# The expert stage of a graph layer on one core: two blocks first, three blocks last

**Trace summary.** How to read it: one execution, slowest core, us unless ns; L and a number is a source line. 1 busy time by engine, 2 the same in 40 slices (tenths; PEclk the granted TensorE clock), 3 DMA queues, 4 the chain that set the end, 5 groups by cost and what they waited for, 6 DMA issues and landing times.

```text
span 2588.8 us, 37451 instructions
## 1 busy us (share of the span) xinstructions
PE 2130.3 (82%) x10197; PEld 1612.4 (62%) x10198; DVE 1368.6 (53%) x3284; ACT 1042.2 (40%) x1622; POOL 1391.3 (54%) x1356
## 2 busy tenths in 40 slices
PE   0001886899999996599989999899999999999998
PEld 0000554566666664477777777787777777777777
DVE  9997774223233233355555555455555555555555
ACT  5433654242332422144343434343534444443446
POOL 4994777710002005665757575757575756666550
PEclk9999998899999997799999999999999999999999
DMA  3001342122122203333333332333333323333360
GB/s 106 0 0 34 109 125 77 31 85 64 66 97 81 81 25 92 94 95 90 104 86 102 92 103 84 102 90 102 86 103 91 102 85 96 94 86 102 93 68 11
DMA packets 138294, 209.41 MB, mean 81 GB/s; under 512 B 47548, under 2 KB 101168, under 8 KB 138032
## 3 DMA queue, kind: packets, MB, share of 16 engines
q0 software_dynamic: 55840, 133.15, 19.5%
q10 hardware_dynamic: 57228, 66.83, 8.0%
q1 hardware_dynamic: 25092, 7.73, 1.3%
HBM read 177.88 MB, written 29.21 MB: 80 GB/s over the span
## 4 chain that ended last, share of the span: by engine, by line
PE 55%; DVE 15%; issue 10%; ACT 8%; POOL 7%; DMA 3%; DVEq 1%; ACTq 1%; POOLq 0%; SPq 0%
PE ps L892 14%; POOL ring L362 7%; PE ps L847 7%; PE ps L839 7%; PE ps L922 4%; PE ps L924 3%; PE ps L923 3%; ACT h_h L667 3%; DMA ring<-xn_rows,gather_idx 2%; PE ps L948 2%; PE ps L821 2%; PE ps L949 2%; PE ps L950 2%; DVE wts L1142 2%; ACT whole L666 2%
## 5 line engine op out<-in xcount | busy, mean ns | idle before, releaser
L362 POOL DMA_INDIRECT ring<-xn_rows,gather_idx x1008 | 1000.0, 992 | 979.0 <-PE ps L892 408.1
L666 ACT ACTIVATE whole<-ps,bn_t,bn_s 128x512 f32<-128x512 f32 (+1 forms) x416 | 319.9, 769 | 810.5 <-PE ps L924 690.6
L892 PE MATMUL ps<-ring,select 128*128 x2000 | 505.6, 404 | 115.2 <-SPq L421 60.9
L892 PEld LDWEIGHTS ps<-ring,select 128*128 128x128 f32 x2000 | 372.2, 197 | 230.2 <-issue 177.2
L1328 DVE TENSOR_SCALAR select<-iota,row_of,recs 128x128 f32<-128x128 f32 x1000 | 300.3, 358 | 246.9 <-PE ps L892 172.7
L1374 DVE TENSOR_TENSOR h_l<-whole,h_h 128x512 fp32r<-128x512 f32 (+1 forms) x416 | 272.1, 672 | 203.2 <-ACT h_h L667 202.5
L667 ACT ACTIVATE h_h<-ps,bn_t,bn_s 128x512 fp32r<-128x512 f32 (+1 forms) x416 | 317.3, 763 | 0.0
L345 POOL DMA_INDIRECT edge_table<-units,adr x233 | 225.2, 967 | 102.9 <-issue 77.0
L1367 DVE SCALAR_TENSOR_TENSOR x<-ps,rt,x 128x256 f32<-128x256 f32 x392 | 163.2, 477 | 161.0 <-PE ps L950 161.0
L948 PE MATMUL ps<-ew_h,h_h 128*128 128x256 f32 x784 | 231.5, 295 | 4.6 <-DVE x L1367 4.6
L949 PE MATMUL ps<-ew_l,h_h 128*128 128x256 f32 x784 | 220.6, 281 | 0.0
(11 more groups left out here) (217 smaller groups left out, 3063.2 us busy)
## 6 DMA issues: line engine op xcount, KB each, us to landing
ring<-xn_rows,gather_idx POOLq DMA_INDIRECT x1008
xa<-in_x ACTq DMA_DIRECT2D x26, 512.0 KB, 3.6
xn_rows<-xa_n ACTq DMA_DIRECT2D x13, 512.0 KB, 3.0
xmid<-xmT ACTq DMA_DIRECT2D x13, 512.0 KB, 3.0
xmT<-xmid ACTq DMA_DIRECT2D x13, 512.0 KB, 5.9
xa_n<-xn_rows ACTq DMA_DIRECT2D x13, 512.0 KB, 6.4
cx<-xm_rows ACTq DMA_DIRECT2D x13, 512.0 KB, 4.8
xm_rows<-xa ACTq DMA_DIRECT2D x12, 512.0 KB, 3.4
```

The source lines that it names most:

```text
L362: pool.indirect_dma_start(ring[:, j, :], None, xn_rows, bass.IndirectOffsetOnAxis(ap=gather_idx[:, half, j % HALF:j % HALF + 1], axis=0),) ...
L666: nc.scalar.activation(whole[:, half, 0:w], src_, func, **k)
L892: mm(ps[:, 6, 0:D], select[:, t, :], ring[:, bass.ds((q % (RING // GT)) * GT + t, 1), :], start=False, stop=False).then_inc(tiles_used, 1)
```

**Timings so far.**

| what | value |
|---|---|
| median of 3 runs | 2594.06 us (2592.14 to 2597.83) |
| the profiled execution | 2590.68 us, span 2588.8 us |
| mean granted TensorE clock | 0.972 |
| TensorE busy, all of the span | 2130.3 us (82%) |
| VectorE busy | 1368.6 us (53%) |
| ScalarE busy | 1042.2 us (40%) |
| GpSimd busy | 1391.3 us (54%) |
| first and last block read, expert stage (L1337) | 997.9 and 2524.0 us |

**Task.**

```python
xn = _layernorm(x, axis=-1)
x = x + _L0_gnn_ref(xn, edge_weight, src, dst) + _L0_mix_ref(xn[None], ...)[0]
x = x + _L0_ffn_ref(_layernorm(x, axis=-1)[None], ...)[0]
...
def _L0_gnn_ref(x, values, row, col):
    msgs = values[:, None] * x[col]
    return jax.ops.segment_sum(msgs, row, num_segments=N_NODES)
...
def _L0_ffn_ref(x, Wr, br, W1, b1, ...):
    feat = jnp.mean(x, axis=0)
    w = jax.nn.softmax(feat @ Wr + br, axis=-1)
    h = jnp.einsum('bfd,edh->bfeh', x, W1) + b1
    h = jax.nn.relu(_bn(h, g1, be1, m1, v1))
    h = jnp.einsum('bfeh,ehk->bfek', h, W2) + b2
    h = jax.nn.relu(_bn(h, g2, be2, m2, v2))
    y = jnp.einsum('bfeh,ehd->bfed', h, Wo) + bo
    return jnp.einsum('bfed,fe->bfd', y, w)
```

**Modification.** The number of blocks is now 49 instead of 52. The first chunk of the expert stage has two blocks (`LEAD`), eleven chunks have four and the last has three (`TAIL_C`). A chunk's experts run at its own width: 256 rows in the first, 512 in the next eleven, 384 in the last. While the first chunk's experts run, four blocks are summed; while the twelfth's run, three. The weights' split, which VectorE did in four parts behind the first four blocks, is done in two parts behind the first two. The zeroing of the rows behind block 48 of `xm_rows` and the waits for it are gone. The loop over chunks runs five times two chunks instead of six times two; the first step and the one before the last are written out. The output of the last chunk is stored in two transfers.

```diff
@@ -41,7 +41,11 @@
 
 EC = -(-E // P)
 LAST_EC = E - (P - 1) * EC
-BLOCKS = CHUNKS * CT
+BLOCKS = TILES
+LEAD = 2
+TAIL_C = TILES - LEAD - (CHUNKS - 2) * CT
+C_LOOPED = (CHUNKS - 3) // 2
+assert LEAD * P >= MIN_W and 0 < TAIL_C <= CT and CHUNKS - 3 == 2 * C_LOOPED
 UNIT = 4
 FILLERS = UNIT - 1
 LIVE = EC + FILLERS * TILES
@@ -285,9 +289,27 @@
                     step(it * 2 + b, b, it)
             last(FULL, 0, FULL // 2)
 
+        def c_ahead(eng, first, step, last):
+
+            first()
+            step(0, 0, LEAD, CT)
+            with eng.Fori(0, C_LOOPED) as it:
+                for q in (0, 1):
+                    step(it * 2 + (1 + q), 1 - q, CT, CT)
+            step(CHUNKS - 2, (CHUNKS - 2) % 2, CT, TAIL_C)
+            last(CHUNKS - 1, (CHUNKS - 1) % 2, TAIL_C)
+
+        def block_no(i, k):
+
+            return k if isinstance(i, int) and i == 0 else i * CT + (LEAD - CT + k)
+
+        def c_rows(a, i, nt):
+
+            return a[bass.ds(block_no(i, 0) * P, nt * P), :].rearrange("(t p) d -> p t d", p=P)
+
         def half_block(eng, i, k, half):
 
-            a, z = (eng.value_load(group_i[0:1, bass.ds(i * CT + k + q, 1)], min_val=0, max_val=MAX_GROUPS) for q in (0, 1))
+            a, z = (eng.value_load(group_i[0:1, bass.ds(block_no(i, k) + q, 1)], min_val=0, max_val=MAX_GROUPS) for q in (0, 1))
             middle = (a + z) // 2
             return (a, middle) if half == 0 else (middle, z)
 
@@ -335,7 +357,7 @@
                         pool.wait_ge(step_added, k - 1)
                     nc.gpsimd.tensor_tensor(place[:, :], place[:, :], step[(k - 1) % 2][:, :], ALU.add).then_inc(step_added, 1)
 
-            pool.wait_ge(zeroed, 16 * 5)
+            pool.wait_ge(zeroed, 16 * 4)
             pool.wait_ge(adr_ready, 1)
             pool.wait_ge(units_ready, 2)
             for j in range(UNITS):
@@ -402,8 +424,6 @@
             quarter = TT * 2 // 4
             for q in range(4):
                 sp.dma_start(tab[:, q * quarter:(q + 1) * quarter], zeros[:, 0:quarter]).then_inc(zeroed, 16)
-            sp.dma_start(xm_rows[TILES * P:ROWS, :].rearrange("(p r) d -> p (r d)", p=P),
-                         zeros[:, 0:(ROWS // P - TILES) * D]).then_inc(zeroed, 16)
 
             for half in (0, 1):
...
@@ -699,32 +718,33 @@
                     relu(i, 1, e, w)
 
             def c_first():
-                c_sqrt(0)
-                x2_evac(0, first=True)
-                r_exps(0, 0)
-                relu(0, 0, 0, CW)
-
-            def c_step(i, b, it):
+                c_sqrt(0, LEAD)
+                x2_evac(0, LEAD * P, first=True)
+                r_exps(0, 0, LEAD)
+                relu(0, 0, 0, LEAD * P)
+
+            def c_step(i, b, nt, nt_next):
                 act.wait_ge(x1_ready, i + 1)
-                act.dma_start(cx[:, :, :], x_rows(xm_rows, i + 1)).then_inc(cx_in, 16)
+                act.dma_start(cx[:, 0:nt_next, :], c_rows(xm_rows, i + 1, nt_next)).then_inc(cx_in, 16)
 
                 def next_input():
-                    x2_evac(i + 1)
-                    r_exps(i + 1, 1 - b)
-
-                experts(i, b, CT, lambda: c_sqrt(i + 1), next_input)
-                relu(i + 1, 0, 0, CW)
+                    x2_evac(i + 1, nt_next * P)
+                    r_exps(i + 1, 1 - b, nt_next)
+
+                experts(i, b, nt, lambda: c_sqrt(i + 1, nt_next), next_input)
+                relu(i + 1, 0, 0, nt_next * P)
                 act.wait_ge(y_added, (i + 1) * (EXP + 1) + 1)
-                act.dma_start(x_rows(out, i), x1[b][:, :, :]).then_inc(out_stored[b], 16)
-
-            def c_last(i, b, it):
-                experts(i, b, TAIL_T)
+                act.dma_start(c_rows(out, i, nt), x1[b][:, 0:nt, :]).then_inc(out_stored[b], 16)
+
+            def c_last(i, b, nt):
+                experts(i, b, nt)
                 act.wait_ge(y_added, (i + 1) * (EXP + 1) + 1)
-                act.dma_start(out[FULL * CW:N, :], x1[b][0:TAIL_ROWS, 0, :]).then_inc(out_stored[b], 16)
-
-            ahead(act, c_first, c_step, c_last)
-            for b in (0, 1):
-                act.wait_ge(out_stored[b], 16 * (FULL // 2 + 2 - b))
+                act.dma_start(c_rows(out, i, nt - 1), x1[b][:, 0:nt - 1, :]).then_inc(out_stored[b], 16)
+                act.dma_start(out[(TILES - 1) * P:N, :], x1[b][0:TAIL_ROWS, nt - 1, :]).then_inc(out_stored[b], 16)
+
+            c_ahead(act, c_first, c_step, c_last)
+            act.wait_ge(out_stored[0], 16 * (CHUNKS // 2 + 3))
+            act.wait_ge(out_stored[1], 16 * (CHUNKS // 2 + 1))
 
 
         @block.tensor
...
@@ -976,35 +996,35 @@
                             ins = mm(tile(4, j), wT[:, j * P:(j + 1) * P], ebo_s[:, :], start=True, stop=True)
                         ins.then_inc(bias_ps, 1)
                     else:
-                        if next_input and e == EXP - 1:
-                            router(i + 1)
+                        if next_nt and e == EXP - 1:
+                            router(i + 1, next_nt)
                         third(i, e - 1, nt)
 
             def c_first():
-                for k in range(CT):
+                for k in range(LEAD):
                     block_sum(0, k, 0)
                     block_sum(0, k, 1)
-                turn_x2(0)
-                router(0)
+                turn_x2(0, LEAD)
+                router(0, LEAD)
                 pe.wait_ge(ew_split, EW // 2)
                 pe.wait_ge(bn_ready, 2)
-                first(0, 0, CW)
-
-            def c_step(i, b, it):
+                first(0, 0, LEAD * P)
+
+            def c_step(i, b, nt, nt_next):
                 def between(e, w_):
-                    if (e, w_) in HALF_AT:
+                    if (e, w_) in HALF_AT[0:2 * nt_next]:
                         n_ = HALF_AT.index((e, w_))
                         block_sum(i + 1, n_ // 2, n_ % 2)
 
-                experts(i, b, CT, between, next_input=True)
-                first(i + 1, 0, CW)
-                third(i, EXP - 1, CT)
-
-            def c_last(i, b, it):
-                experts(i, b, TAIL_T)
-                third(i, EXP - 1, TAIL_T)
-
-            ahead(pe, c_first, c_step, c_last)
+                experts(i, b, nt, between, nt_next)
+                first(i + 1, 0, nt_next * P)
+                third(i, EXP - 1, nt)
+
+            def c_last(i, b, nt):
+                experts(i, b, nt)
+                third(i, EXP - 1, nt)
+
+            c_ahead(pe, c_first, c_step, c_last)
 
 
         @block.vector
...
@@ -1384,63 +1404,64 @@
 
             start = here["base"] + here["n"]
             here["base"], here["n"] = start, 0
-            for k in range(CT):
+            for k in range(LEAD):
                 block(0, k, 0)
                 block(0, k, 1)
-                block_rows(0, k, 0, 16)
-                for c in range(k * EW // CT, (k + 1) * EW // CT, 2):
+                block_rows(0, k, 0)
+                for c in range(k * EW // LEAD, (k + 1) * EW // LEAD, 2):
                     v.wait_ge(ew_high, c // 2 + 1)
                     V.tensor_tensor(ew_l[:, c:c + 2, :].bitcast(F32R), ew_l[:, c:c + 2, :], ew_h[:, c:c + 2, :].bitcast(F32),
                                     ALU.subtract).then_inc(ew_split, 1)
-            x2_norm(0, 0)
-            low_x2(0)
-            shares(0, 0)
-            low_layer(0, 1, 0, CW)
+            x2_norm(0, 0, LEAD)
+            low_x2(0, LEAD * P)
+            shares(0, 0, LEAD)
+            low_layer(0, 1, 0, LEAD * P)
             PER_C = here["n"]
             loop0 = start + PER_C
 
-            def c_step(i, b, it):
+            def c_step(i, b, nt, nt_next):
                 here["base"], here["n"] = loop0 + i * PER_C, 0
+                w, w_next = nt * P, nt_next * P
 
                 def between(e, w_):
-                    if (e, w_) in HALF_AT:
+                    if (e, w_) in HALF_AT[0:2 * nt_next]:
                         n_ = HALF_AT.index((e, w_))
                         block(i + 1, n_ // 2, n_ % 2)
                         if n_ % 2:
-                            block_rows(i + 1, n_ // 2, 1 - b, 16 * (it + 1 + b))
+                            block_rows(i + 1, n_ // 2, 1 - b)
 
                 for e in range(EXP):
                     between(e, 0)
                     if e + 1 < EXP:
-                        low_layer(i, 1, e + 1, CW)
+                        low_layer(i, 1, e + 1, w)
                     between(e, 1)
                     if e == NORM_AT:
-                        x2_norm(i + 1, 1 - b)
+                        x2_norm(i + 1, 1 - b, nt_next)
                     if e == EXP - 1:
-                        low_x2(i + 1)
-                        shares(i + 1, 1 - b)
-                    low_layer(i, 2, e, CW)
+                        low_x2(i + 1, w_next)
+                        shares(i + 1, 1 - b, nt_next)
+                    low_layer(i, 2, e, w)
                     if e == 0:
-                        add_offsets(i, b, CT)
+                        add_offsets(i, b, nt)
```

(84 more changed lines are left out.)

**Outcome.** Change in run time: -1.6%.

The changed kernel takes 2553.43 us (median of 4 runs, 2551.86 to 2559.06) against 2595.49 us of the kernel before in the same runs: ratio of the means 0.9843, 95% interval 0.9823 to 0.9863. The prediction was 2556 us. Its profiled execution has a span of 2549.6 us, 39.2 us less than before.

What follows compares the result with a forecast made beforehand. The gather was to bound the lead and first step, TensorE the steady steps. Terms 1046 + 96 + 4 + 1235 + 114 + 56 gave 2551 us of span, against 2588.8; predicted time 2556 us, range 2544 to 2572.

Steps and rivals of the forecast that it cites:

- The blocks without rows: Three empty blocks at the end, no longer summed: dropping them was to give back a few tenths of a microsecond each.
- The next to last step: Step before the tail: from 95.3 us with one block summed to three blocks, at 9.4 us each, 114 us.
- The lead: Opening stretch of sums alone, paced by the gather: two blocks fewer save 51 us; first step starts near 1046 us.
- The first step: First chunk's experts beside four sums: the gather binds, 80 us plus 16 us behind the last sum, 96 us.
- The steady steps: Ten steps between the first ones and the next to last, set by TensorE: unchanged at 123.5 us each, 1235 us.
- a ring less full: Step following the first finds fewer gathered tiles waiting in the ring: 4 us added.
- The tail: Last chunk's experts alone: 56 us at width 384 with three blocks, against 37.8 us at width 256.
- The feared slower way: Gather-bound first step keeps the granted clock at 0.9: four steps 13 us longer each, about 2606 us; slower 0.03.

**Why the total came out right and four of its terms did not.**

**The main cause.** Two things made the kernel faster: three blocks without rows are no longer summed, and two blocks instead of four are summed alone at the start. In spans, with those three blocks gone and four still first, the kernel went from 2588.8 to 2568.3 us (20.5 us); with two blocks first instead of four it went on to 2549.6 us (18.7 us). By medians the first is 25 us of 42 us (2568.41 against 2593.46 us) and the second some 15 to 17 us. The second is a remainder: the lead got 52.5 us shorter (113.7 to 61.2 us) and the first step 6.6 us, while the next to last step got 24.7 us longer and the tail 21.5 us. Another 7.2 us of it lie in nine steady steps, and no run shows a cause for these.

**The blocks without rows: the step that failed.** The prediction gave them "a few tenths of a microsecond each". A block has at least two groups of four tiles even when no edge belongs to it, so each of the three was gathered, selected and summed over eight tiles: 1000 tiles before, 976 after. With these blocks gone and four still first, the next to last step, which had summed them, went from 96.8 to 78.7 us. That is 6 us for each block, about 4 us for the matmuls of its tiles and 2 us for the rest. The count of selections (x1000 on the page of the kernel before) could have shown it beforehand: 49 blocks of some 20 tiles need no more than 980.

**The next to last step, mis-sized by 11 us.** A block's cost was put at 9.4 us and the step, with three blocks to sum, at 114 us. It took 103.4 us. The 9.4 us were the difference to a step that was held to sum one block and summed 40 tiles; that step was also read as 95.3 us, where the load and the store that bound it give 96.8 us. Measured in steps with 512 rows of experts and no blocks without rows: 78.7 us with one block summed (the last, of 16 tiles), 90.7 us with two, 103.4 us with three, 122.4 to 123.3 us with four. Another block, with the router, the turning and the wider input that come with it, costs 12 to 13 us until the fourth, which costs 19 to 20 us.

**The lead, right.** It was said that halving it saves 51 us of gathering, and that the gather sets the pace at 1.25 us a tile, which is 25 us for a block of 20 tiles. A block costs 25.7 to 26.8 us: the lead took 113.7 us with four blocks, 88.0 us with three, 61.2 us with two. The forecast start of the first step was 1046 us, the measured one 1044.7 us.

**The first step, right in its limit and 23 us short.** The prediction said that the gather binds this step, in which the first chunk's experts run beside the sums of four blocks, and it does. With three blocks of experts the step took 118.7 us and with two 118.9 us, and with two thirds of the first chunk's expert products left out, in one run, still 118.2 us. But it was put at 96 us. The sums took 93.1 us, not 80: the ring was full, so GpSimd issued nothing until 1050.7 us (6 us); then 64 tiles came at 1.25 us (80 us), and the last rows had to land and be summed (7 us). Behind the last sum came 25.8 us, not 16. In them lie the statistics and turning of the next input, its first layer at the full 512 rows, and 10.2 us at a granted clock of 0.50, of which about 5 us are loss (an estimate: half of them). TensorE, put at 80 us of work in this step, was busy 95.1 us at a clock of 0.90. So of the 22.7 us of TensorE time that the smaller chunk saved here, only 7.2 us came off the step.

**The steady steps, 11 us better than forecast.** Ten of them took 1223.6 us instead of 1235, and the 4 us set aside for a ring less full were not needed. Nine of them measured 122.5 us each with two blocks first and 122.4 us with three, but 123.1 us before, 123.3 us with four first, and again 123.3 us with two first and fewer products in the first chunk. Neither the code of the loop nor the place in the ring goes with that. Each of these figures comes from one execution, and the four executions of the changed kernel differ as much among themselves: their spans are 2549.6, 2550.0, 2552.7 and 2556.7 us, and the trace is of the shortest. So it is open what the cause is, and whether the change made these steps shorter at all.

**The tail, right within 3 us.** 59.0 us against 56: with three blocks at 384 rows TensorE is busy 50.4 us of it, where with one block at 256 rows ScalarE was the busiest engine by a little (27.6 us of 36.2, TensorE 26.9 us).

**The feared slower way did not come.** The prediction's worst case was a granted clock of 0.9 for four steps, 13 us each (on 2556 us that makes 2608 us, not the 2606 us written). The clock was 0.90 over the first step alone and 1.00 in the steady ones. The Trainium skill, TensorE: Matmul & The Clock Gate, section "Part 1: The HAM clock gate", says that the throttled state is the default and activity releases it; the trace agrees in that the clock was 0.67 in the lead, where TensorE was busy 33 of 61 us, and 1.00 over the steady steps, where it was busy 1029.5 of 1102.8 us. In the 10.2 us at 0.50 at the end of the first step, though, TensorE was busy throughout.

The sum of the forecast was 2551 us of span and the measured span 2549.6 us because +23 us in the first step and +3 us in the tail met -11 us, -4 us and -11 us elsewhere, and -1 us at the start. That the total came within 2 us of its sum is luck: 26 us of one sign met 27 us of the other. The direction, the halved lead and the limit of the first step were forecast; the prices were not.

**What to carry to other kernels.**

Count the work of padded parts in the trace before calling them empty: a floor somewhere in the code (here two groups of four tiles for each block) can make them cost half of a real one (6 us against 12 to 13). Shrinking the first chunk of a pipeline shortens the lead, and it shortens the step behind it only until the producer (here the gather) binds that step: two blocks first gave no shorter first step than three. What a shorter lead moves to the other end comes back in the tail, where no sums overlap it (41.5 us with two blocks, 59.0 us with three). With three blocks first and two last the kernel took 2542.7 us, 10.7 us less than with two first and three last, by medians of separate comparisons.

**What the runs showed of the hardware beyond expectation.**

In the trace of the changed kernel two short stops of TensorE, 2.1 us before the last sums and 2.8 us before the turning of the next input, were followed by 10.2 us at a granted clock of 0.50 although it was busy throughout. Matmuls of 256 columns started 0.12 us apart before that stretch and 0.21 us apart in it. And taking away 184 matmuls, 14 us of TensorE busy time (95.1 to 81.1 us), from a step that waits for the gather changed its length by 0.7 us, while its mean clock fell from 0.90 to 0.81 (one run).
